# A transformer block with cross-attention on one core: one batch's self-attention moved into the loop, the other's interleaved with the first expert

## The edit

From step 229 on the steps go in pairs: the score products of the two sides alternate, and their ring has five banks, two of them those of the row maxima. Batch 0's output projection, first layer norm and self-attention stand inside these pairs on every engine, one stage to a pair on TensorE. Behind the loop come batch 1's stages, and the gate and up products of expert 0 are made by halves, those of batch 0 between batch 1's stages. Buffers of batch 0 lie in the space of the mask that the row maxima read. The diff, cut to its core:

```diff
+LATE_RING = 5
-SCALES_AT = (182, 223, 244)
+SCALES_AT = (182, 223, 250)
+RSTD_AT = 238
+SELF_EXP_AT = STEPS - 5
+FIRST_LATE = STEPS - LEAD_A + 1
+ATTN_AT = FIRST_LATE
+TURN_AT, QUERY_AT, KEY_AT, SELF_AT, VALUE_AT, WEIGHT_AT, OUT_AT = (FIRST_LATE + 8 + 2 * i for i in range(7))
 def ring_order():
-    for s in range(-LEAD_A, STEPS):
+    for s in range(-LEAD_A, FIRST_LATE):
...
+    for s in range(FIRST_LATE, STEPS, 2):
...
+        if s + LEAD_B < STEPS:
+            order += [("scores", s + LEAD_B + side, c) for c in range(2) for side in range(2)]
     return order + [("fold", PAIRS - 1, 0)]
+LATE_TURN = min(TURN[job] for job in JOBS if job[0] == "scores" and job[1] >= FIRST_LATE + LEAD_B)
+def ring_slot(turn):
+    if turn < LATE_TURN:
+        return turn % RING
+    slot = (turn - LATE_TURN) % LATE_RING
+    return (LATE_TURN + slot) % RING if slot < RING else slot
+def turn_freed_by(turn):
+    if turn < LATE_TURN + RING:
+        return turn - RING
+    return turn - LATE_RING if turn >= LATE_TURN + LATE_RING else None
...
+        RING_BANK = [ring[:, 0, :], ring[:, 1, :], ring[:, 2, :], ps_a[:, 1, 0:512], ps_a[:, 1, 512:1024]]
+        GATE_BANK = (BANK[3], BANK[1])
+        HALF_BANK = ((BANK[4], BANK[5], BANK[6], BANK[7]), (BANK[3], BANK[2], BANK[0], BANK[1]))
# GpSimd
             for g in range(STEPS):
...
+                if g == RSTD_AT:
+                    rstds(1, tiles_of(0))
                 if g in SCALES_AT:
                     scale_sums(SCALES_AT.index(g))
-            rstds(1)
-            pool.wait_ge(xn_ready, 2 * T)
-            low_weights(0, 0)
-            rstds(2)
-            pool.wait_ge(xnT_split, T)
-            low_weights(0, 1)
+            rstds(2, tiles_of(0))
+            low_up(0, 0)
+            rstds(3, tiles_of(1))
+            low_up(0, 1)
+            rstds(4, tiles_of(1))
+            for e in range(2):
+                low_down(0, e)
# ScalarE
+                    if n == SELF_EXP_AT and c == 0:
+                        self_exp(0)
...
+            high_up(0, 0)
+            copy_oT(PAIRS - 1)
+            store_o(PAIRS - 1)
+            high_late(0)
             copy_aT()
-            high_up(0, 0)
+            copy_late(0)
             high_down(0, 0)
+            high_up(0, 1)
+            act.wait_ge(x1T_ps, 2)
...
+            self_exp(1)
...
+            for f in range(FT):
+                half_silu(0, f)
+            high_late(1)
+            copy_late(1)
+            for f in range(FT):
+                half_high(0, f)
+            act.wait_ge(gate_sub, 1)
...
+            for f in range(FT):
+                half_silu(1, f)
+                half_high(1, f)
+            high_down(0, 1)
# VectorE, behind the last row maximum
             find_empty()
-            for n in range(len(SUMS_AT), B * KIN - 1):
-                for part in range(SUM_PARTS):
-                    sum_strips(n, part)
-            tile_stats(0, 1, add_attention)
+            tile_stats(0, TB, add_attention)
+            variance(tiles_of(0))
+            last = len(SUMS_AT)
+            sum_strips(last, 0)
+            sum_strips(last, 1)
+            norm_batch(1, 0)
+            sum_strips(last, 2)
+            sum_strips(last, 3)
+            turn_early()
+            sum_strips(last, 4)
+            early_qk(0, q2T[0])
+            sum_strips(last, 5)
+            early_qk(1, k2T[0])
+            self_maxima(0)
+            copy_values(0)
+            invert_sums(0)
+            inverted[0] = count[0]
+            turn_early_weights()
+            tile_stats(0, TB, add_self_attention)
+            variance(tiles_of(0))
+            norm_batch(2, 0)
             normalise()
-            tile_stats(1, T, add_attention)
-            layer_norm(1)
...
+            low_batch(0)
+            tile_stats(TB, T, add_attention)
+            variance(tiles_of(1))
+            read_logits(0)
+            norm_batch(3, 1)
+            self_maxima(1)
+            copy_values(1)
+            invert_sums(1)
+            inverted[1] = count[0]
+            tile_stats(TB, T, add_self_attention)
+            variance(tiles_of(1))
+            norm_batch(4, 1)
+            for f in range(FT):
+                half_product(0, f)
+            low_batch(1)
+            for f in range(FT):
+                half_low(0, f)
+            read_logits(1)
# TensorE
             def take_turn(job):
-                if TURN[job] >= RING:
-                    pe.wait_ge(ring_done, TURN[job] - RING + 1)
-                return ring[:, TURN[job] % RING, :]
+                if turn_freed_by(TURN[job]) is None:
+                    pe.wait_ge(a_max, STEPS)
+                elif TURN[job] >= RING:
+                    pe.wait_ge(ring_done, turn_freed_by(TURN[job]) + 1)
+                return RING_BANK[ring_slot(TURN[job])]
...
+            def late_steps(s):
+                g = s + LEAD_B
...
+                if g < STEPS:
+                    masked = g if unit_of(g) in PE_UNITS else g + 1
+                    for c in range(2):
+                        add_mask(masked, c)
+                    for c in range(2):
+                        for k in range(2):
+                            for side in range(2):
+                                scores(g + side, c, k)
+                values(s)
+                if s + 1 < STEPS:
+                    values(s + 1)
+                if s == ATTN_AT:
+                    pe.wait_ge(a_max, STEPS)
+                    project_attn(0)
+                if s == TURN_AT:
+                    turn_first(0)
+                if s == QUERY_AT:
+                    self_project(0, 0)
+                if s == KEY_AT:
+                    self_project(0, 1)
+                if s == SELF_AT:
+                    self_scores(0)
+                if s == VALUE_AT:
+                    self_values(0)
+                if s == WEIGHT_AT:
+                    turn_weights(0)
+                if s == OUT_AT:
+                    self_output(0)
-            for s in range(EARLY - LEAD_A, STEPS):
+            for s in range(EARLY - LEAD_A, FIRST_LATE):
                 step(s)
-            pe.wait_ge(a_max, STEPS)
-            project_attn(0, 1)
+            for s in range(FIRST_LATE, STEPS, 2):
+                late_steps(s)
             fold_o(PAIRS - 1)
-            project_attn(1, T // 2)
+            turn_second(0)
             turn_attn()
-            project_attn(T // 2, T)
...
+            project_attn(1)
+            gate_logits(0)
...
+            def up_half(b, f):
+                for m in range(2):
                     for a in range(KIN):
+                        col = m * F + f * P
+                        ins = product(HALF_BANK[b][f][:, m * TQ:(m + 1) * TQ], up_high[:, 0, a, col:col + P],
+                                      up_low[:, 0, a, col:col + P], xnT_high[:, a, columns(b)],
+                                      xnT_low[:, a, columns(b)], a == 0, a == KIN - 1)
+                ins.then_inc(up_ps, 1)
+            pe.wait_ge(up_split, 1)
+            pe.wait_ge(xnT_split, 1)
+            up_half(0, 0)
+            up_half(0, 1)
+            turn_first(1)
+            self_project(1, 0)
+            self_project(1, 1)
+            self_scores(1)
+            self_values(1)
+            up_half(0, 2)
+            turn_weights(1)
+            self_output(1)
+            up_half(0, 3)
+            turn_second(1)
+            pe.wait_ge(xnT_split, 2)
+            for f in range(FT):
+                if f == FT - 1:
+                    pe.wait_ge(gate_sub, 1)
+                up_half(1, f)
+                if f == 0:
+                    gate_logits(1)
-            pe.wait_ge(xnT_split, T)
-            up(0, 0)
-            pe.wait_ge(gate_sub, 1)
             with pe.Fori(0, NE // 2 - 1) as i:
```

More of the change, by code:

```diff
@@ L144, in ring_order @@
             order += [("scores", s + LEAD_B, 0), ("scores", s + LEAD_B, 1)]
+    for s in range(FIRST_LATE, STEPS, 2):
+        for both in (s, s + 1):
+            if rows_due(both) is not None:
+                order.append(("rows", rows_due(both), 0))
+            if fold_due(both) is not None:
+                order.append(("fold", fold_due(both), 0))
+        if s + LEAD_B < STEPS:
+            order += [("scores", s + LEAD_B + side, c) for c in range(2) for side in range(2)]
     return order + [("fold", PAIRS - 1, 0)]
@@ L302, in perceiver_block @@
         var_ready, rstd_ready, xn_ready = (sem(n) for n in ("var_ready", "rstd_ready", "xn_ready"))
+        x1T_ps, x1T_ready, x2T_ps, x2T_ready = (sem(n) for n in ("x1T_ps", "x1T_ready", "x2T_ps", "x2T_ready"))
         xnT_ps, xnT_ready = (sem(n) for n in ("xnT_ps", "xnT_ready"))
@@ L713, in _, with high_late, copy_late, self_exp @@
                     high_q()
[L715 to L720, removed]
+            def high_late(b):
+                act.wait_ge(x2T_ps, b + 1)
+                act.activation(by_tile(xnT_high, b), BANK[2].rearrange("p (t a q) -> p t a q", t=TB, a=KIN),
```

(176 more changed lines are left out.)

176 lines of the change are left out of this document (86 added, 90 removed).

## The computation

```python
x = x + xattn(layernorm(x), ctx, ctx, wq, wk, wv, wo, mask)   # softmax(q k^T / 4, masked) v, then wo
# xh = layernorm(x) in 16 groups of 16 rows per batch; width 256, one head
q, k, v = xh @ Wq.T + bq, xh @ Wk.T + bk, xh @ Wv.T + bv
x = x + softmax(q @ k.T) @ v
# xf = layernorm(x), 512 rows; 8 experts, F = 512
p = softmax(xf @ gate_w)
w = the two largest of p, divided by their sum, 0 elsewhere
x = x + sum over e of w[:, e] * ((silu(xf @ gate[e]) * (xf @ up[e])) @ down[e])
```

## Baseline

| what | value |
|---|---|
| time, median of 3 runs | 678.47 us (672.71 to 678.6) |
| the profiled execution's own time; its span | 683.08 us; 681.3 us |
| mean granted TensorE clock of it | 0.965 |
| PE, DVE, ACT, POOL busy | 658.5, 454.4, 430.8, 434.4 us |
| last row maximum ends | 465.8 us |
| the loop's last values end | 502.2 us |
| first product of expert 0 | 542.5 us |

### Its profile

One profiled execution on the slowest core, in us unless ns is written; L12 is line 12 of the kernel. 1 busy time (PEld: TensorE's weight loads), 2 busy tenths in 40 slices (PEclk: granted clock), 3 DMA queues, 4 the chain that ended last, 5 costly groups with the idle time before them and its releaser, 6 DMA issues.

```text
span 681.3 us, 14281 instructions
## 1 busy us (share of the span) xinstructions
PE 658.5 (97%) x5638; PEld 432.1 (63%) x5638; DVE 454.4 (67%) x801; ACT 430.8 (63%) x772; POOL 434.4 (64%) x250
## 2 busy tenths in 40 slices
PE   5999999999999999999999999999979799999998
PEld 4888777545555555555555555555545588888888
DVE  5454488658888888888899989998021454444443
ACT  4656443548878887888888877887742545444431
POOL 5455454648889888988898889787844225444410
PEclk9999999559999999999999999999998799999999
DMA  9789988426454646364896695521102022222000
GB/s 318 268 284 304 325 213 252 70 28 110 69 92 71 115 70 94 70 111 74 121 223 112 117 137 94 84 45 38 61 1 92 1 93 73 102 100 96 0 1 31
DMA packets 35118, 77.67 MB, mean 114 GB/s; under 512 B 7153, under 2 KB 17906, under 8 KB 30834
## 3 DMA queue, kind: packets, MB, share of 16 engines
q1 hardware_dynamic: 35058, 76.85, 49.0%
HBM read 55.32 MB, written 21.50 MB: 113 GB/s over the span
## 4 chain that ended last, share of the span: by engine, by line
PE 84%; issue 4%; DMA 4%; SPq 3%; POOL 2%; DVE 2%; ACT 1%; POOLq 0%; ACTq 0%
PE ps_v L1251 21%; PE ring L1234 18%; PE ps_a L1194 10%; PE ring L1221 7%; PE ring L1131 4%; PE ring L1132 4%; PE ring L1133 4%; PE ps_a L1131 4%; PE ps_a L1132 3%; PE ps_a L1133 3%; DMA ctx_raw<-ctx_in 3%; PE ps_v L1131 2%; PE ps_v L1133 1%; PE ps_v L1132 1%; SPq L390 1%
## 5 line engine op out<-in xcount | busy, mean ns | idle before, releaser
L925 DVE CUSTOM_DVE_ANT_0 xnT<-ps_a,mask_bias 128x1024 bf16<-128x1024 f32 x256 | 310.8, 1223 | 59.4 <-PE ps_a L1194 56.5
L593 POOL TENSOR_TENSOR probs_main<-probs_main,mask_int 128x1024 int32<-128x1024 int32 x110 | 259.6, 2379 | 53.4 <-ACT probs_main L734 52.5
L734 ACT ACTIVATE probs_main<-ring 128x512 f32<-128x512 f32 x440 | 237.7, 596 | 67.9 <-PE ring L1234 57.8
L1234 PE MATMUL ring<-qst,kst_late 50*128 50x256 f32 x800 | 151.6, 310 | 0.0
L1234 PEld LDWEIGHTS ring<-qst,kst_late 50*128 50x128 f32 x800 | 109.7, 189 | 63.3 <-ACT probs_main L734 28.8
L1194 PE MATMUL ps_a<-kst_late,qst 50*128 50x512 f32 x400 | 148.7, 464 | 0.0
L1251 PE MATMUL ps_v<-probs_main,V 128*17 128x256 f32 x1760 | 141.2, 394 | 1.1 <-POOL probs_main L593 1.1
L538 POOL TENSOR_TENSOR ctx_low<-ctx_raw,ctx_high 128x1024 fp32r<-128x1024 f32 x14 | 33.9, 2422 | 44.6 <-ACT ctx_high L666 44.5
L1194 PEld LDWEIGHTS ps_a<-kst_late,qst 50*128 50x128 f32 x400 | 61.0, 193 | 2.0 <-issue 1.1
L641 POOL TENSOR_TENSOR down_low<-V,down_high 128x1024 fp32r<-128x1024 f32 x8 | 19.2, 2395 | 56.7 <-ACT down_high L787 56.7
L1221 PE MATMUL ring<-mask_turned,ident_bf 64*64 64x512 bf16 x512 | 55.2, 413 | 0.1
(11 more groups left out here) (201 smaller groups left out, 1097.8 us busy)
## 6 DMA issues: line engine op xcount, KB each, us to landing
kst_late<-k_parts SPq DMA_DIRECT2D x150, 128.0 KB, 4.7
k_parts<-kp_main SPq DMA_DIRECT2D x20, 512.0 KB, 4.2
ctx_raw<-ctx_in SPq DMA_DIRECT2D x16, 512.0 KB, 5.8
V<-up_w SPq DMA_DIRECT2D x8, 1024.0 KB, 4.8
k_parts<-kp_odd SPq DMA_DIRECT2D x12, 512.0 KB, 3.9
kst_first<-k_parts SPq DMA_DIRECT2D x42, 128.0 KB, 4.3
V<-down_w SPq DMA_DIRECT2D x8, 512.0 KB, 3.9
o_rows<-w_q SPq DMA_DIRECT2D x12, 256.0 KB, 2.3
```

Of the source, the lines that this page charges most:

```text
L593: pool.tensor_tensor(tile.bitcast(I32), tile.bitcast(I32), keep, ALU.mult).then_inc(pool_masked, 1)
L734: act.activation(probs(g)[:, c * 512:(c + 1) * 512], ring[:, TURN["scores", g, c] % RING, :], ACT.Exp).then_inc(ring_done, 1)
L925: dve.tensor_tensor_reduce(unused[:, a % 2 * 1024:(a % 2 + 1) * 1024], ps_a[:, a % 2, :], mask_bias[:, t, keys * 1024:(keys + 1) * 1024], ...
L1234: ins = pe.matmul(bank[:, k * Q:(k + 1) * Q], kst(half)[base:base + ROWS, key:key + P], qst[base:base + ROWS, slot, :], start=not masked, ...
```

## Timing with the edit

Change in run time: +1.2%.

The changed kernel is slower. Its median is 684.02 us (682.41 to 688.65, 4 runs) against 678.4 us (672.71 to 678.6, 4 runs); the ratio is 1.0116, with a 95% interval from 1.0074 to 1.0159. Medians in this document are of all runs, and ratios leave out the runs counted as slow, so that the two can differ by some tenths of a per cent.

A forecast was written before the change was run, and what follows sets the result against it. GpSimd's masking was to pace the loop at 2.39 us per pair, and waits the chain behind it. Loop +5, chain -9, expert 0's early products -5 gave -9 to -10 us: 668.5 us, range 660 to 676.

The forecast's parts named there:

- the middle one of the forecast's sum: Behind the loop: the self-attention chain stays a sequence of waits with half the tiles, 31 us for 40.3 us, counted as -9.
- The loop: Last stretch after the row maxima: with batch 0's products put into the pairs, it should end about 5 us later.
- 12 us of batch 0's products: In the loop: estimated TensorE work moved in from behind it, under half of 31.83 us, less low-clock cost and what stays.
- 4 us that the pairs save: In the loop: GpSimd's 2.39 us sets the pace instead of 2.78 us, saving 0.4 us in each of 11 pairs.
- 3 us of slack: In the loop: the 0.29 us per pair that TensorE has over takes 3 us of batch 0's products.
- Expert 0's early products: Behind the loop: the chain's pauses take expert 0's first products for batch 0, saving 5.2 us.
- The way to the other side: TensorE's in-order queue waits for VectorE in the loop, batch 1's chain gets no shorter: about 687 us; chance of slower 0.06.

## Afterwards

### Why the prediction was wrong

The forecast was 668.5 us, from 660 to 676, and faster; the kernel takes 684.02 us, and by the ratio 1.2% more than before.

**The main cause.** VectorE's normalisations behind the loop now start beside GpSimd's subtractions of the weights, and are held up until those end. Three normalisations of two tiles took 4.90, 4.93 and 2.75 us where 0.73 us is enough, 10.4 us too much in all, and each lies on the path to TensorE's next transpose, which waited 11.2 us in front of them. With three waits that keep the subtractions behind the normalisations, and nothing else changed, those waits of TensorE fell to 2.2 us, the stretch from the loop's end to expert 0's first product for batch 1 fell from 43.53 to 30.46 us and the time to 677.87 us. With the one such wait taken out of the kernel before, and nothing else changed, that kernel rose from 676.99 to 684.33 us. The loss hangs on this cause. The distance to the forecast doesn't, in full: without the collisions the loop's stretch is 5.9 us longer than before, the chain 9.9 us shorter and the next stretch 0.1 us longer, about 4 us saved where 9 to 10 were forecast.

The Trainium skill states the mechanism: its page "SBUF — State Buffer", section "Who interferes with whom", says that VectorE and GpSimd share one pair of SBUF ports, that whichever engine takes it first keeps it for the whole instruction, and that `tensor_scalar` between SBUF tensors, and `tensor_tensor` with two SBUF inputs against a GpSimd instruction that reads SBUF, are among the operations that can need it. No trace shows the ports, but the times agree with what the page says: the normalisation is a `tensor_scalar`, began 0.07 us after a subtraction of 4.50 us and took 4.90 us; the small product of two SBUF operands took 2.31 us for 0.22 us; and a subtraction of VectorE with one operand in PSUM took 0.69 us in the middle of a GpSimd subtraction, and 0.69 us with GpSimd idle.

**The step that failed** is the middle one of the forecast's sum: that the chain behind the loop stays a sequence of waits with half the tiles and takes 31 us for 40.3 us. It took 43.53 us. The size was right for the chain alone, 30.46 us once the collisions were gone. What the step left out was GpSimd: the diff takes away the two waits in front of its subtractions, and the prediction names neither these subtractions nor what the waits kept apart.

The profile of before showed what was to come, in VectorE's timeline and GpSimd's at the loop's last maxima:

```profile
465.91 0.75 DVE L981 TENSOR_SCALAR empty<-neg_max 128x2 f32<-128x2 f32 x1
466.70 0.17 DVE L982 RECIPROCAL empty<-empty 128x2 f32<-128x2 f32 x1
466.90 2.09 DVE L983 TENSOR_SCALAR empty<-empty 128x2 f32<-128x2 f32 x1
```

```profile
464.27 4.70 POOL L593 TENSOR_TENSOR probs_main<-probs_main,mask_int 128x1024 int32<-128x1024 int32 x2 [1.83 <-ACT probs_main L734]
```

Two `tensor_scalar` on 128x2 elements take 0.75 and 2.09 us beside GpSimd's masking, where the reciprocal between them takes 0.17 us. In a pause of GpSimd a `tensor_scalar` on 128x4 elements takes 0.17 us too:

```profile
509.53 0.17 DVE L870 TENSOR_SCALAR var_eps<-mean_var 128x4 f32<-128x4 f32 x1
```

**The loop** was to end 5 us later, 12 us of batch 0's products less 4 us that the pairs save and 3 us of slack. It ended 5.9 us later (42.32 us for 36.39 us). The eight stages of batch 0 take 12.2 us there, counted from their starts to the starts of what follows (1.9, 0.6, 1.8, 1.9, 1.1, 3.4, 0.4 and 1.1 us); without them the stretch would be 30.1 us, so that the pairs save 6.3 us of the 7 us expected. A pair without them takes 2.00 us for the 2.78 us of before.

**Expert 0's early products** were to save 5.2 us. They saved 1.0 us: the stretch from its first product for batch 1 to its first down product is 23.47 us for 24.48 us, although half of the first expert's gate and up products lie ahead of it. With the three waits it is 24.63 us, with a fourth that frees a small VectorE product 22.95 us. So one more collision holds about 1.7 us of the 5.2 us. The rest was not isolated. In the trace it stands beside a granted clock of 0.80 for 0.89 before, and beside the gate's products for batch 1, which now fall into this stretch and take 1.6 us at a clock of 0.50. The clock alone does not explain it: with TensorE's earlier pauses filled it was 0.93 in this stretch, which still took 22.96 us, and TensorE waited 3.3 us of them for VectorE's part of the hidden tiles.

**The way to the other side** named 687 us, near what came, for another reason: that TensorE would stall in the loop for VectorE, seven times 2 us, and that waits and not work made the chain. In the loop the longest wait was 1.45 us, for GpSimd, and the chain did shorten with the work.

**The low clock** was the strongest rival after the fact: the granted clock between the loop and the first product for batch 1 was 0.79, before 0.86. Filling TensorE's three pauses with idle products took it to 0.96, the normalisations stayed at 4.91, 5.01 and 2.80 us, and the time went only to 682.72 us, which is not clear of the changed kernel's. Without the collisions the clock was 0.94 with nothing added.

### What to carry to other kernels

A wait for data that the waiting engine does not use may still keep two engines apart: before it is dropped, look at what each would then run beside. Look for VectorE's `tensor_scalar` between SBUF tensors, and its `tensor_tensor` on two of them, on the path that sets the end, and put GpSimd's long instructions behind them by a semaphore; 1 to 3 us of delay for GpSimd shortened the chain by 13 us here. When the pauses of a chain are to be filled with other work, count the time of every engine that the filling needs, and not only of the one that pauses.

### What the runs showed of the hardware

A VectorE instruction that is held up this way shows as busy, not as waiting: 4.90 us of "busy" for 0.73 us of work, and the idle time in front of it ends with GpSimd's short `rstd` operation, so that the columns of idle time never name the subtraction that holds it. The spread of a group does show it: in the changed kernel single normalisations of the same shape, 128x256, take from 0.40 to 4.61 us.

Size is no protection. A product of 128x32 elements took 2.31 us beside a subtraction, one of 128x2 elements 2.09 us beside a masking. Two queued subtractions of 4.50 and 2.40 us, with no pause between them, held four tiles of VectorE's for 7.58 us: one tile came through when the first ended, and the rest after the second.

The granted clock followed the pauses: in the kernel with the collisions the output projection of batch 1, behind a pause of 3.33 us, ran at a granted clock of 0.50 and took 3.75 us, and with the pauses filled it ran at 1.00 and took 1.97 us. So a blocked stretch also cost some of the time behind it.
